# Four stages per image in a transformer block kernel: products grouped by tiling mode, one weighting per pair of experts

### What does this kernel compute?

```python
ln   = lambda v, eps: (v - mean(v)) / sqrt(var(v) + eps)     # over the 64 channels
n1   = ln(x, 1e-6)                                           # (16, 32, 32, 64)
q, k, v = n1 @ Wq + bq, n1 @ Wk + bk, n1 @ Wv + bv           # 8, 8 and 64 channels
x    = x + softmax(einsum('bhwd,bhvd->bhwv', q, k)) @ v      # within a row of 32 tokens
t    = ln(x.reshape(-1, 64), 1e-5)
p    = softmax(t @ gate_w + gate_b)                          # 8 experts
cw   = p where p is one of the token's two largest, else 0
x    = x + sum_e cw[:, e] * (gelu(t @ W1[e] + b1[e]) @ W2[e] + b2[e])   # hidden size 128
```

### Which lines change?

- The eight slots become four stages. A stage runs two first products one after the other, then small products, then both 512-column halves of one pair's second products, one stage behind the gelus that they need.
- The small products of one iteration are placed by stage: transpose for the experts and attention product (first), gate and attention output products (second), transposes of the first norm and of the first output half (third), q/k product and second output half (fourth). The scores stand behind the second products of the first stage, next to no other small product.
- `ps_y` is one tile of 1024 columns, written for the next pair once the last was weighted. VectorE weights 1024 columns in one instruction, four per image in place of eight. GpSimd still adds 512 columns at a time. `gy` has two tiles of 1024 columns.
- Both output halves go through `za` (before: `zb` and `za`), and the second half's additions to `resid` come at the start of the next iteration, ahead of that iteration's attention product.
- The scores move to an image of their own (s = c + 3, a = c + 4, n = c + 5), so that the pipeline runs from iteration -5 to 17.

```diff
-LAG = 4
+STAGES = SLOTS // 2
-def second_product(slot, base, offset):
-    return Img(base, offset - (slot < LAG)), (slot - LAG) % SLOTS
+def second_product(stage, base, offset):
+    return Img(base, offset - (stage == 0)), (stage - 1) % STAGES
...
-    first, last = 2, IMAGES - 4
-    for it in range(-4, first):
+    first, last = 2, IMAGES - 6
+    for it in range(-5, first):
...
-    for it in range(last, IMAGES + 1):
+    for it in range(last, IMAGES + 2):
...
-        gy = sb("gy", [P, 2, CHUNK])
+        gy = sb("gy", [P, 2, TOKENS])
-        ps_y = pb("ps_y", [P, 2, CHUNK])
+        ps_y = pb("ps_y", [P, TOKENS])
...
# TensorE
+                for stage in range(STAGES):
+                    if c.exists():
+                        hidden_product(2 * stage)
+                        hidden_product(2 * stage + 1)
+                    if stage == 0:
+                        if b.exists():
+                            norm2_transpose()
+                        if z.exists():
+                            z_product()
+                    if stage == 1:
+                        if b.exists():
+                            gate_product()
+                        if z.exists():
+                            o_product()
+                    if stage == 2:
+                        if a.exists():
+                            norm1_transpose()
...
+                            y_transpose(0)
+                    if stage == 3:
+                        if a.exists():
+                            qk_product()
...
+                            y_transpose(1)
+                    c2, pair = second_product(stage, base, off)
+                    if c2.exists():
+                        wait(pe, h_ready, SLOTS * c2.m + 2 * pair + 2)
+                        wait(pe, y_weighted, EPAIRS * c2.m + pair)
+                        for chunk in range(CHUNKS):
+                            at = slice(chunk * CHUNK, (chunk + 1) * CHUNK)
+                            for half in range(2):
+                                last = mm(ps_y[half * CH:(half + 1) * CH, at], w2_sb[:, pair + EPAIRS * half, :],
+                                          h[:, 2 * pair + half, at])
                         last.then_inc(mm2_done, 1)
+                    if stage == 0 and s.exists():
+                        score_product()
...
+                def z_product():
+                    wait(pe, pt_ready, z.m + 1)
+                    if y_last.exists():
+                        wait(pe, y_read, CHUNKS * (y_last.m + 1))
...
# VectorE
+                n, a, s, z, b, y, y_last = (Img(base, off + d) for d in (5, 4, 3, 2, 1, -1, -2))
+                for stage in range(STAGES):
+                    if stage == 0:
+                        run(output_first, y_last, 1)
+                        run(output_second, y_last, 1)
+                        if n.exists():
+                            first_sum(n)
+                        if a.exists():
+                            norm_squares(0, a)
+                        if n.exists():
+                            norm_mean(0, n)
+                        if a.exists():
+                            norm_var(0, a, LN1_EPS)
+                    if stage == 1:
+                        run(score_max, s)
+                        run(score_shift, s)
+                        run(gate_logits, b)
+                        run(gate_max, b)
+                        run(gate_shift, b)
+                        run(attention_added, z)
+                        run(first_ranks, b)
+                        run(second_sum, z)
+                        run(first_rank, b)
+                        if z.exists():
+                            norm_mean(1, z)
+                        run(first_choice, b)
+                    if stage == 2:
+                        run(score_sum, s)
+                        run(without_first, b)
+                        run(score_inverse, s)
...
+                            norm_squares(1, z)
+                        run(second_choice, b)
+                        if z.exists():
+                            norm_var(1, z, LN2_EPS)
+                        run(output_first, y, 0)
+                        run(both_choices, b)
+                        run(output_second, y, 0)
+                    if stage == 3:
+                        run(gate_weights, b)
+                        run(probs_by_key, s)
+                        run(weights_by_expert, b, Img(base, off))
+                        run(second_norm, z)
+                    c, pair = second_product(stage, base, off)
+                    if c.exists():
+                        wait(dve, mm2_done, EPAIRS * c.m + pair + 1)
+                        wait(dve, cw_loaded[c.par][pair], 32 * (c.half + 1))
...
+                        nc.vector.scalar_tensor_tensor(dst, ps_y[:, :], b2_col[:, pair:pair + 1],
+                                                       cw_all[c.par][:, pair, :], ALU.add, ALU.mult)\
                           .then_inc(y_weighted, 1)
```

More of the change, by code:

```diff
@@ L247, in body @@
             def body(base, off):
[L248 to L262, removed]
+                b, y = Img(base, off + 1), Img(base, off - 2)
                 if y.exists():
@@ L269, in body @@
                         sp.dma_start(out_img[y.m, :, tiles, :], resid[:, y.m, tiles, :]).then_inc(out_stored, 16)
+                if b.exists():
+                    wait(sp, cwt_ready, b.m + 1)
+                    for r in range(QUADS):
+                        rows = slice(r * WIDTH, (r + 1) * WIDTH)
+                        sp.dma_start(cw_dram[b.m, :, :].rearrange("(i k) (t q) -> k t i q", i=2, q=P)
+                                     .rearrange("k t i q -> (k t) i q")[:, :, rows],
+                                     cw_t[rows, :].rearrange("p (i q) -> p i q", i=2)).then_inc(cw_stored[b.par], 16)
+                    wait(sp, y_weighted, EPAIRS * (b.m - 1))
+                    wait(sp, cw_stored[b.par], CW_STORES * (b.half + 1))
+                    for pair in range(EPAIRS):
+                        for half in range(2):
+                            sp.dma_start(cw_all[b.par][half * CH:(half + 1) * CH, pair, :],
+                                         cw_dram[b.m, half * EPAIRS + pair, :].unsqueeze(0).to_broadcast([CH, TOKENS]))\
+                              .then_inc(cw_loaded[b.par][pair], 16)
             iterations(sp, body)
@@ L308, in body @@
             def body(base, off):
[L309 to L326, removed]
+                n, a, s, z = (Img(base, off + d) for d in (5, 4, 3, 2))
+                for stage in range(STAGES):
+                    if stage == 1 and a.exists():
+                        wait(pool, rstd_ready[0], a.m + 1)
+                        wait(pool, z_done, a.m - 1)
+                        pool.tensor_tensor(xn1[a.par][:, :, :], xc[0][:, :, :],
                                            rstd[0][:, :].unsqueeze(2).to_broadcast([P, TILES, CH]),
                                            ALU.mult).then_inc(xn_ready[0], 1)
[L329 to L333, removed]
+                    if stage == 2 and z.exists():
+                        center(1, z)
+                    if stage == 2 and n.exists():
+                        center(0, n)
+                    if stage == 2 and s.exists():
+                        wait(pool, soft_step, SOFT_STEPS * s.m + 2)
+                        wait(pool, pt_ready, s.m)
                         pool.tensor_tensor(probs[:, :, :], sc_exp[:, :, :],
@@ L336, in body @@
                                            ALU.mult).then_inc(probs_ready, 1)
[L337 to L343, removed]
+                    if stage == 2 and z.exists():
+                        inverse_root(1, z)
+                    c, pair = Img(base, off - (stage < 2)), (stage - 2) % STAGES
+                    if c.exists() and pair > 0:
+                        wait(pool, y_weighted, EPAIRS * c.m + pair + 1)
+                        for half in range(CHUNKS):
+                            at = slice(half * CHUNK, (half + 1) * CHUNK)
+                            wait(pool, gy_added, ADDS * c.m + CHUNKS * (pair - 1) + half - 1)
+                            pool.tensor_tensor(acc[c.par][:, at], acc[c.par][:, at], gy[:, pair % 2, at], ALU.add)\
+                                .then_inc(gy_added, 1)
+                    if stage == 0 and a.exists():
+                        inverse_root(0, a)
+                    if stage == 3 and n.exists():
+                        pool.wait_ge(const_ready, CONSTANTS)
+                        wait(pool, xc_ready[0], n.m + 1)
+                        pool.tensor_tensor(resid[:, n.m, :, :], resid[:, n.m, :, :],
+                                           bv_all[:, :].unsqueeze(1).to_broadcast([P, TILES, CH]),
+                                           ALU.add).then_inc(x_biased, 1)
             iterations(pool, body)
@@ L357, in body, with hidden @@
             def body(base, off):
```

(144 more changed lines are left out.)

213 lines of the change are left out of this document (38 added, 175 removed).

### What did one profiled run look like?

One profiled execution on the slowest core, in us unless ns is written; L12 is line 12 of the kernel. 1 busy time (PEld: TensorE's weight loads), 2 busy tenths in 40 slices (PEclk: granted clock), 3 DMA queues, 4 the chain that ended last, 5 costly groups with the idle time before them and its releaser, 6 DMA issues.

```text
span 423.0 us, 9361 instructions
## 1 busy us (share of the span) xinstructions
PE 400.7 (95%) x2992; PEld 171.8 (41%) x2992; DVE 319.3 (75%) x768; ACT 265.9 (63%) x320; POOL 256.4 (61%) x231
## 2 busy tenths in 40 slices
PE   5778899999999999999999999999999999999994
PEld 5657453434334343434334343434334442423221
DVE  2266859798888889798888889798888768575544
ACT  1344568677666848687666848677666847574740
POOL 7655554856657583856657583856657544552535
PEclk9999999999999999999999999999999999999998
DMA  5990080718054351817063351817063452718362
GB/s 121 178 183 2 7 198 12 191 29 186 16 139 91 99 128 31 196 26 189 11 148 78 92 134 30 196 26 184 15 152 74 101 128 58 170 43 183 85 143 50
DMA packets 43942, 43.64 MB, mean 103 GB/s; under 512 B 31632, under 2 KB 35728, under 8 KB 43920
## 3 DMA queue, kind: packets, MB, share of 16 engines
q1 hardware_dynamic: 42736, 43.06, 44.9%
q10 hardware_dynamic: 1184, 0.30, 0.3%
HBM read 38.62 MB, written 4.72 MB: 102 GB/s over the span
## 4 chain that ended last, share of the span: by engine, by line
PE 78%; DVE 8%; issue 7%; POOL 4%; ACT 1%; DMA 1%; POOLq 0%; DVEq 0%
PE ps_h L649 28%; PE ps_y L649 25%; PE za L649 11%; PE zb L649 6%; PE za L664 2%; PE zb L690 2%; PE zb L664 2%; DVE probs_t L564 2%; PE zb L679 1%; POOL rstd L306 1%; DMA resid<-in_x 1%; POOL acc L342 1%; DVE cw L529 1%; POOL xn L326 1%; POOL xc L299 1%
## 5 line engine op out<-in xcount | busy, mean ns | idle before, releaser
L371 ACT ACTIVATE h<-ps_h,b_col 128x1024 f32<-128x1024 f32 x128 | 142.2, 1115 | 83.7 <-PE ps_h L649 83.2
L342 POOL TENSOR_TENSOR acc<-acc,gy 128x512 f32<-128x512 f32 x96 | 122.2, 1276 | 114.5 <-DVE gy L639 114.1
L649 PE MATMUL ps_h<-x2t,w_sb 64*128 64x512 f32 x512 | 144.9, 644 | 0.0
L649 PE MATMUL ps_y<-h,w_sb 128*64 128x512 f32 x512 | 137.0, 614 | 0.4 <-DVE gy L639 0.3
L639 DVE SCALAR_TENSOR_TENSOR gy<-ps_y,b_col,cw_all 128x512 f32<-128x512 f32 x96 | 71.5, 745 | 23.8 <-PE ps_y L649 20.1
L649 PEld LDWEIGHTS ps_h<-x2t,w_sb 64*128 64x128 f32 x512 | 38.9, 185 | 64.8 <-issue 50.5
L306 POOL TENSOR_TENSOR rstd<-var,minus_half 128x8 f32<-128x8 f32 x32 | 52.6, 1644 | 9.0 <-DVE var L431 8.6
L649 PEld LDWEIGHTS ps_y<-h,w_sb 128*64 128x64 f32 x512 | 26.2, 135 | 59.3 <-DVE acc L639 22.0
L299 POOL TENSOR_TENSOR xc<-resid,mean 128x512 f32<-128x512 f32 x32 | 33.4, 1045 | 19.9 <-DVE mean L421 16.2
L639 DVE SCALAR_TENSOR_TENSOR acc<-ps_y,b_col,cw_all 128x512 f32<-128x512 f32 x32 | 23.9, 747 | 22.3 <-PE ps_y L649 22.0
L355 ACT ACTIVATE sq<-xc 128x512 f32<-128x512 f32 x32 | 20.1, 628 | 20.7 <-POOL xc L299 20.6
(11 more groups left out here) (71 smaller groups left out, 467.2 us busy)
## 6 DMA issues: line engine op xcount, KB each, us to landing
cw_all<-cw_rows SPq DMA_DIRECT2D x128, 256.0 KB, 5.3
out<-resid SPq DMA_DIRECT2D x15, 256.0 KB, 2.6
cw_rows<-cw_t SPq DMA_DIRECT2D x64, 8.0 KB, 1.4
w_sb<-in_L_ffn_W SPq DMA_DIRECT2D x3, 256.0 KB, 5.0
resid<-in_x SPq DMA_DIRECT2D x1, 512.0 KB, 4.4
resid<-in_x SPq DMA_DIRECT2D x1, 256.0 KB, 4.2
resid<-in_x ACTq DMA_DIRECT2D x1, 256.0 KB, 4.6
out<-resid SPq DMA_DIRECT2D x2, 128.0 KB, 2.0
```

The lines of the kernel that those rows point to most:

```text
L342: pool.tensor_tensor(acc[c.par][:, at], acc[c.par][:, at], gy[:, event % 2, :], ALU.add)\
L371: nc.scalar.activation(h[:, slot, :], ps_h[:, slot % 2, :], ACT.Gelu, bias=b1_col[:, e:e + 1])\
L649: return nc.tensor.matmul(*args, start=True, stop=True)
```

### How fast was the old version?

| what | value |
|---|---|
| time, median of three runs (lowest to highest) | 425.03 us (424.93 to 426.43) |
| the profiled execution's own time; its span | 425.07 us; 423.0 us |
| TensorE matmuls busy (granted clock 0.992) | 400.7 us, 95% |
| VectorE busy | 319.3 us, 75% |
| ScalarE busy | 265.9 us, 63% |
| GpSimd busy | 256.4 us, 61% |
| chain that ended last | PE 78%, DVE 8%, issue 7%, POOL 4% |
| first products into ps_h (L649, 512 instructions) | 144.9 us |
| second products into ps_y (L649, 512 instructions) | 137.0 us |
| gelu (L371), mean of one | 1115 ns, 128 times |
| weighting into gy (L639), mean of one; VectorE idle before the group | 745 ns, 96 times; 23.8 us, of it 20.1 us for the second product |

### Faster or slower?

New time over old: 0.960, so faster.

The changed kernel takes 407.94 us (median of four runs, 407.72 to 410.89), the kernel before 425.36 us on the same chip; the ratio is 0.960, 95% interval 0.956 to 0.965.

What follows compares the result with a forecast made beforehand. TensorE was taken to bound the kernel, busy 24.29 of 24.50 us. 425 - 27 (reordered products) + 11 (VectorE's loop) + 3 (fill) - 1 (end) gave about 411 us, range 400 to 423.

Steps and rivals of the forecast that it cites:

- the reordering: TensorE's products per image: fewer tiling mode changes, 24 to 13, save 1.7 us of 23.88, or 27 us over 16 images.
- The two joined terms: TensorE's paired products: first products save 0.20 us a pair, 0.8 per image; second products 0.15 a pair, 0.6 per image.
- The clustered small products: TensorE's small products placed together: fewer mode changes should bring some 0.3 us more per image.
- VectorE's in-order queue: VectorE's steps from gate product to last output half, awaited by the next attention product: 10 to 16 us given back.
- The merged weighting: VectorE's weighting: eight instructions of 0.75 us become four, taking perhaps 0.6 us off its time per image.
- that loop: VectorE's in-order work up to the next image's attention product: 22.8 to 23.4 us per image, against 22.2 for TensorE.
- the prediction's terms, 27 - 11: Over 16 images: 27 us saved on TensorE, less 11 us given back through VectorE's in-order loop.
- The fill and the end: Pipeline one image deeper: 3 us more in the fill; shorter lag of second products: 1 us back at the end.
- The forecast's terms, -16 + 3 - 1: Net saving in the images' loop (27 less 11 us), 3 us more fill, 1 us won at the end.

### Why was the prediction right, and where its terms were not?

The forecast was 411 us, 400 to 423; measured were 407.94 us against 425.36. The main cause of the gain is that TensorE loses time where products of unlike tiling mode meet, and the new order has fewer such meetings, 13 per image in place of 24. That is shown by a run that starts from the changed kernel with its last output additions moved ahead of the weighting (404.0 us) and only moves two groups of output transposes per image from ahead of the joined second products to between their halves, which makes four meetings more. Nothing is added and no wait of TensorE is listed in the middle images of either kernel. Each image takes 22.40 us in place of 21.81 and 22.17 in turn, where the longer one holds a gap of 0.27 us for a late weighting; between images without it the four meetings cost 0.59 us, 0.15 each. The kernel took 412.64 in place of 404.0 us; by the ratios to the kernel before on each run's chip that is 5.9 us, and some of it is a lower granted clock in the first image.

**TensorE bounds the image, and the reordering saves 1.7 us of it.** Right. Without TensorE's waits an image takes 21.86 us after and 23.88 - 0.21 = 23.67 us before: 1.81 us saved. The two joined terms came as forecast: first products 2.12 to 1.92 us a pair, second products 2.02 to 1.87 us. The clustered small products, put at 0.3 us, make up the other 0.4. The Trainium skill has the mechanism in TensorEngine Tiling (Array Packing), section Tiling Modes: going over to another tiling mode, not merely to another tile, drains TensorE. By that rule the meetings are what costs, and the traces agree: 1.81 us for 11 fewer, 0.16 us each.

**VectorE's in-order queue gives part of it back, at the attention product.** Right in mechanism. TensorE waits there for the last output addition, 6.4 us in 11 images. With each weighting split into two instructions the wait grew to 9.4 us and the time to 414.6 us; with the last output additions moved ahead of the weighting the wait vanished and the time fell to 404.0 us. Of the 6.7 us by which splitting lengthened the kernel, 4.7 lie behind the first expert product and 1.1 before it, where the granted clock was lower. The merged weighting, put at 0.6 us of VectorE's time per image, saves about 0.5: 0.66 us each from start to start before, 1.19 for the joined one. The Trainium skill, VectorE: DVE Perf Modes, section Rules for kernel authors, advises fewer VectorE instructions rather than fewer semaphores; the run with split weightings agrees, since it kept the semaphores and added only four instructions per image.

**The size of that loop failed.** It was put at 22.8 to 23.4 us per image in place of 22.2, 10 to 16 us given back in all (by its own figures up to 1.2 us per image, or 19 us). The images in the middle took 22.39 to 22.56 us and the waits for the output addition sum to 6.4 us. The prediction also took no account of the waits that the kernel before had at the same product, 4.0 us for `probs_t` over the run, and which are gone. Over the experts' stretch TensorE's listed waits grew only from 4.9 to 8.5 us, 3.6 net, and without them it fell from 360.1 to 331.9 us: 28.2 us saved against the 27 forecast. 28.2 - 3.6 is, but for rounding, the 24.5 us by which the stretch shortened; the prediction's terms, 27 - 11, gave 16.

**The fill and the end failed.** One image more of depth was put at 3 us and cost 5.9: the first expert product starts at 51.23 in place of 45.33 us. TensorE waits there twice 2.3 us for ScalarE's copy of the transposed norm, but with that copy moved ahead of ScalarE's squares the kernel took 410.3 us and both waits came back as waits for VectorE's second norm, of 3.6 and 2.8 us. The first of these norms came at nearly the same time with and without the move (36.8 and 36.6 us), the second 11.1 us behind the gate product in both, so the chain over VectorE and GpSimd is what is long. At the end 1 us was to be won and 1.6 were lost. The trace shows the waits of the last image: 1.5 us of the last second product for the weighting of the one `ps_y` tile, 2.7 us of the output transposes for GpSimd's sum (1.6 and 0.6 us before), and 1.1 us of the second output half for the shared bank. No run tested the end.

The sum, -24.5 + 5.9 + 1.6 = -17.0 us, is the spans' difference (423.0 to 406.0). The forecast's terms, -16 + 3 - 1, came to -14: the loop gave back 7.4 us less than forecast and the fill and the end cost 5.5 more, so that the nearness of 411 to 407.94 is in part luck.

**Grouping alone would not have done it.** With only the first products joined in the kernel before, the four pairs saved 0.76 us of TensorE's image, but it then waited 1.62 us for VectorE and the kernel took 433.0 us, slower than 425.2. With the joined products of the changed kernel taken apart it took 476.7 us, an image of 26.73 us: 1.75 us more than 21.86 without waits, from the meetings, and 3.12 us of waits, 2.65 of them for ScalarE and new. Where VectorE is busy 21 of 24.5 us, the order in which its queue meets the products weighs as much as TensorE's own saving.

### What carries over to other kernels?

Price a meeting of unlike tiling modes from start-to-start times in the trace, once with like and once with unlike neighbours, and multiply by the meetings that a new order removes. Then follow each product that changes place through the queues of the other engines: joining alone made this kernel slower, as TensorE then waited for VectorE, which had little slack. A deeper pipeline pays its fill once; read its length from the dependent chain of the engines in the trace's fill, not from the bottleneck's busy time.

### What did the runs show of the hardware?

Some VectorE operations take longer when they meet GpSimd's. In the changed kernel the small product `cw`, recorded at 0.28 us in the fill, took 1.17 us from 203.69, and the second norm 1.04 us from 206.70 where it took 0.69 us in the kernel before (214.69). GpSimd at that time:

```profile
203.45 2.51 POOL L336 TENSOR_TENSOR acc<-acc,gy 128x512 f32<-128x512 f32 x2 [0.55 <-DVE gy L662]
205.92 1.27 POOL L345 TENSOR_TENSOR resid<-resid,bv_all 128x512 f32 x1
```

The small product ends at 204.86, just behind GpSimd's first addition (203.45 plus about 1.26 us), and the norm at 207.74, 0.55 us behind GpSimd's second entry (207.19): both as if they had begun when GpSimd's operation ended. The Trainium skill, SBUF — State Buffer, section SBUF: two separate sides, states that VectorE and GpSimd share one port pair as an exclusive lock, and that a VectorE operation with two SBUF inputs contends for it with a GpSimd operation that reads SBUF. Both of these have two, and the rows agree. Other rows do not: GpSimd's power `rstd` (128x8, 1.64 us) reads SBUF too, yet the 0.28 us of `cw` at 50.73 lie inside one (50.22 to 51.86), and in the kernel before an operation on two inputs of SBUF (`top`, 128x64 elements) took 0.22 us at 205.12 inside another (204.71 to 206.34). The two delays, about 0.9 and 0.35 us, lie in the part of VectorE's queue that TensorE waits for; no run removed them.

The granted clock dips in the fill after TensorE's idle time, and not at the same place in every kernel. In the run with ScalarE's copy moved, TensorE stood idle 3.59 us ahead of 36.77 us, and the windows from 36 to 44 us read, first for the changed kernel, then for that run (the clock is the third number from the right; 0.50 is 1.2 GHz):

```profile
36.00:44.00 8.00, 7.14 (x122) 6.47 (x121) 3.12 (x9) 1.59 (x3) 2.69 (x2) 0.92 0.02 4
```

```profile
36.00:44.00 8.00, 6.46 (x95) 5.80 (x96) 2.96 (x7) 1.27 (x3) 2.86 (x3) 0.50 0.01 4
```

In the profile with split weightings the dip (0.79) came between 44 and 52 us and the first expert product 1.1 us later than in the changed kernel, whose fill has the same instructions. Differences of 1 to 2 us between these kernels can lie there alone.
